# Orders of steps of their own for fill and drain of a software-pipelined audio tower, in place of the loop's order with holes

### What does this kernel compute?

```python
h = tok(x)                              # 9-tap convolution to 64 features over the patch norm, gated: (128, 117, 64)
h = h + attn0(layernorm(h))             # 8 heads of linear causal attention
h = h + ffn0(layernorm(h))              # shared MLP + top 2 of 4 experts (3 layers)
h = h + attn1(layernorm(h))             # windowed softmax attention, 8 heads, windows of 64
h = h + ffn1(layernorm(h))              # top 2 of 16 experts, with a layernorm on its output

def _L0_attn_ref(s, Q, E):
    qs = jnp.einsum('bti,hij->bhtj', s, Q)
    Omega = jnp.einsum('bhtj,buj->bhtu', qs, s) * jnp.tril(jnp.ones((n_t, n_t)))
    es = jnp.einsum('hij,buj->bhui', E, s)
    return jnp.einsum('bhtu,bhui->bti', Omega, es)

def _L1_ffn_ref(x, gate_w, gate_b, w1, b1, w2, b2, gamma, beta):
    topk_vals, topk_idx = jax.lax.top_k(x @ gate_w + gate_b, 2)
    topk_w = jax.nn.softmax(topk_vals, axis=-1)
    h = jax.nn.relu(jnp.einsum('bsh,ehf->bsef', x, w1) + b1)
    expert_out = jnp.einsum('bsef,efh->bseh', h, w2) + b2
    sel = jnp.take_along_axis(expert_out, topk_idx[:, :, :, None], axis=2)
    y = x + jnp.sum(topk_w[..., None] * sel, axis=2)
    return (y - mean(y)) / jnp.sqrt(var(y) + 1e-5) * gamma + beta
```

### Which lines change?

Two tables are added, one for the fill and one for the drain, which name each step with its group: `A.load.0@2` is that step for group 2, and in the drain `@-1` is the last group. They hold the same steps as the iterations written out before, for each engine in an order of its own; the place of `late` is in the table of the fill too. The table of the loop is as it was. The diff, cut to parts of the tables and the code that walks them:

```diff
+FILL = {
+    "sp": (
+        "A.load.0@0 A.load.0@1 A.load.0@2 A.load.0@3 C.spread.0@0 A.load.0@4 C.spread.0@1 A.load.0@5 E.keep.0@0 "
+        "E.spread.0@0 E.spread.1@0 C.spread.0@2 A.load.0@6 E.keep.0@1 E.spread.0@1 C.spread.0@3 E.spread.1@1 "
+        "E.keep.0@2 E.spread.0@2 A.load.0@7 E.spread.1@2 C.spread.0@4 F.store.0@0"),
+    "pe": (
+        "A.load.0@0 A.power.0@0 A.conv.0@0 A.out.0@0 A.load.0@1 A.power.0@1 B.feat.0@0 A.conv.0@1 B.query.0@0 "
+        "A.out.0@1 B.query.1@0 A.load.0@2 B.omega.0@0 B.zed.0@0 B.omega.1@0 B.zed.1@0 B.omega.2@0 B.zed.2@0 "
+        "B.omega.3@0 B.zed.3@0 A.power.0@2 B.r.0@0 B.out.0@0 B.feat.0@1 A.conv.0@2 B.query.0@1 A.out.0@2 "
+        "B.query.1@1 B.omega.0@1 B.zed.0@1 B.omega.1@1 C.feat.0@0 B.zed.1@1 C.gate.0@0 B.omega.2@1 B.zed.2@1 "
+        "B.omega.3@1 B.zed.3@1 B.r.0@1 B.out.0@1 C.h1.0@0 C.rows.0@0 C.h1.1@0 A.load.0@3 C.hs.0@0 C.h2.0@0 "
+        "C.h2.1@0 A.power.0@3 C.h2s.0@0 A.conv.0@3 C.mlp.0@0 C.out.0@0 B.feat.0@2 A.out.0@3 B.query.0@2 "
+        "C.feat.0@1 B.query.1@2 D.feat.0@0 B.omega.0@2 D.qk.0@0 B.zed.0@2 C.gate.0@1 B.omega.1@2 B.zed.1@2 "
+        "D.v.0@0 B.omega.2@2 D.score.0@0 B.zed.2@2 B.omega.3@2 D.score.1@0 B.zed.3@2 D.flip.0@0 B.r.0@2 B.out.0@2 "
+        "D.mix.0@0 C.h1.0@1 C.rows.0@1 D.score.2@0 D.flip.1@0 C.h1.1@1 D.mix.1@0 A.load.0@4 C.hs.0@1 D.score.3@0 "
...
+    "dve": (
+        "A.load.0@0 A.low.0@0 A.power.0@0 A.gate.0@0 A.fold.0@0 A.load.0@1 A.out.0@0 B.center.0@0 B.var.0@0 "
+        "A.low.0@1 B.scale.0@0 A.power.0@1 A.fold.0@1 A.gate.0@1 A.out.0@1 B.center.0@1 A.load.0@2 B.omega.0@0 "
+        "B.omega.1@0 A.low.0@2 B.omega.2@0 B.omega.3@0 late A.power.0@2 B.var.0@1 B.scale.0@1 B.out.0@0 "
+        "C.center.0@0 A.gate.0@2 A.fold.0@2 C.var.0@0 C.scale.0@0 A.out.0@2 B.omega.0@1 B.omega.1@1 C.gate.0@0 "
...
+DRAIN = {
...
+    "pe": (
...
+        "E.out.5@-3 E.rows.0@-2 E.in.7@-3 D.flip.0@-1 D.score.1@-1 D.mix.0@-1 E.out.6@-3 D.score.2@-1 D.flip.1@-1 "
+        "E.out.7@-3 D.mix.1@-1 E.fold.0@-3 D.flip.2@-1 D.score.3@-1 E.in.0@-2 D.mix.2@-1 E.in.1@-2 D.flip.3@-1 "
+        "E.in.2@-2 D.mix.3@-1 E.out.0@-2 E.out.1@-2 D.project.0@-1 E.in.3@-2 D.out.0@-1 E.out.2@-2 E.out.3@-2 "
+        "E.in.4@-2 E.feat.0@-1 E.in.5@-2 E.gate.0@-1 E.in.6@-2 E.out.4@-2 E.out.5@-2 E.rows.0@-1 E.out.6@-2 "
+        "E.in.7@-2 E.out.7@-2 E.fold.0@-2 E.in.0@-1 E.in.1@-1 E.out.0@-1 E.in.2@-1 E.out.1@-1 E.in.3@-1 "
+        "E.out.2@-1 E.in.4@-1 E.out.3@-1 E.in.5@-1 E.out.4@-1 E.in.6@-1 E.out.5@-1 E.in.7@-1 E.out.6@-1 "
+        "E.out.7@-1 E.fold.0@-1"),
...
+    "dve": (
...
+        "E.weights.0@-2 D.score.0@-1 D.score.1@-1 D.mix.0@-1 D.score.2@-1 E.sum.0@-3 D.mix.1@-1 E.mul.0@-2 "
+        "E.mul.1@-2 E.mul.2@-2 D.score.3@-1 D.mix.2@-1 F.var.0@-3 E.mul.3@-2 F.scale.0@-3 D.mix.3@-1 E.mul.4@-2 "
+        "E.mul.5@-2 D.out.0@-1 E.center.0@-1 E.var.0@-1 E.scale.0@-1 E.mul.6@-2 E.top.0@-1 E.weights.0@-1 "
+        "E.mul.7@-2 E.sum.0@-2 F.var.0@-2 E.mul.0@-1 E.mul.1@-1 E.mul.2@-1 E.mul.3@-1 F.scale.0@-2 E.mul.4@-1 "
+        "E.mul.5@-1 E.mul.6@-1 E.mul.7@-1 E.sum.0@-1 F.var.0@-1 F.scale.0@-1"),
...
@@ -373,14 +556,19 @@
                 for stage, step, k, lag in schedule(name, it):
                     steps[stage + "." + step](Group(eng, it, lag, known), k)
 
-            for t in range(STAGES):
-                iteration(t)
-                if t == 1 and late:
-                    late()
+            def listed(words, base):
+                for word in words.split():
+                    if word == "late":
+                        late()
+                        continue
+                    word, g = word.split("@")
+                    stage, step, k = word.split(".")
+                    steps[stage + "." + step](Group(eng, base + int(g), 0, {}), int(k))
+
+            listed(FILL[name], 0)
             with eng.Fori(STAGES, NG) as it:
                 iteration(it)
-            for t in range(NG, NG + STAGES - 1):
-                iteration(t)
+            listed(DRAIN[name], NG)
```

More of the change, by code:

```diff
@@ L111 @@
 STAGES = 1 + max(int(word.split("+")[1]) for words in ORDER.values() for word in words.split())
+FILL = {
[32 rows of a table added]
+    "act": (
[23 rows of a table added]
+    "dve": (
[25 rows of a table added]
+    "pool": (
[4 rows of a table added]
+}
+DRAIN = {
[36 rows of a table added]
+    "act": (
[22 rows of a table added]
+    "dve": (
[24 rows of a table added]
+    "pool": (
[4 rows of a table added]
+}
 def schedule(name, it):
```

### What does the profiler show before the change?

One profiled execution on the slowest core, in us unless ns is written; L12 is line 12 of the kernel. 1 busy time (PEld: TensorE's weight loads), 2 busy tenths in 40 slices (PEclk: granted clock), 3 DMA queues, 4 the chain that ended last, 5 costly groups with the idle time before them and its releaser, 6 DMA issues.

```text
span 1845.1 us, 40736 instructions
## 1 busy us (share of the span) xinstructions
PE 1750.1 (95%) x13216; PEld 897.1 (49%) x13216; DVE 1235.2 (67%) x3335; ACT 1013.9 (55%) x1956; POOL 415.5 (23%) x431
## 2 busy tenths in 40 slices
PE   4678899999999999999999999999999999999886
PEld 2234445555555455555554555555555555544431
DVE  3235667777777777777777777777777777776652
ACT  2134465565555655656566566665665666555542
POOL 1001112222122222221222222212222222122221
PEclk8659899999999999999999999999999999999997
DMA  2000221212222212122221222222212122222222
GB/s 95 6 17 17 60 51 35 63 39 61 62 62 62 45 41 56 43 62 62 62 62 39 46 51 48 62 62 62 60 36 51 46 53 62 57 58 57 58 46 51
DMA packets 82247, 95.46 MB, mean 52 GB/s; under 512 B 23952, under 2 KB 81680, under 8 KB 82064
## 3 DMA queue, kind: packets, MB, share of 16 engines
q1 hardware_dynamic: 82192, 94.76, 22.5%
HBM read 89.70 MB, written 5.03 MB: 51 GB/s over the span
## 4 chain that ended last, share of the span: by engine, by line
PE 80%; issue 13%; POOL 3%; DVE 2%; ACT 2%; POOLq 1%; DMA 0%; DVEq 0%; SPq 0%; ACTq 0%
PE p_in L709 10%; PE p_out L724 9%; PE p_bc L546 6%; PE p_conv L485 6%; PE p_bc L553 6%; PE p_win L662 6%; PE p_bc L536 3%; PE p_win L680 3%; PE p_bc L595 3%; PE p_win L670 3%; PE p_bc L561 3%; PE p_bc L635 3%; PE p_bc L618 3%; PE p_conv L502 1%; PE p_win L663 1%
## 5 line engine op out<-in xcount | busy, mean ns | idle before, releaser
L938 ACT ACTIVATE hid_e<-p_in 128x936 f32<-128x936 f32 x256 | 242.8, 948 | 99.1 <-PE p_in L709 88.8
L709 PE MATMUL p_in<-scaled,plain 64*128 64x468 f32 x1024 | 268.1, 586 | 9.2 <-ACT hid_e L938 4.2
L724 PE MATMUL p_out<-hid_e,plain 128*64 128x468 f32 x1024 | 252.5, 573 | 0.0
L1060 DVE TENSOR_TENSOR omega<-p_bc,plain 117x936 f32<-117x936 f32 x128 | 144.9, 1132 | 124.2 <-PE p_bc L546 120.9
L1216 POOL TENSOR_TENSOR rstdF<-varF,minus_half 117x4 f32<-117x4 f32 x32 | 32.9, 1027 | 856.2 <-DVE varF L1043 856.2
L1168 DVE TENSOR_TENSOR scaled<-featsE,w_allE 128x468 f32<-128x468 f32 x256 | 173.7, 689 | 15.9 <-issue 6.0
L1147 DVE TENSOR_REDUCE neg_max<-p_win 128x8 f32<-128x512 f32 x128 | 88.1, 688 | 95.6 <-PE p_win L663 95.3
L553 PE MATMUL p_bc<-omega,normedB 117*64 117x468 f32 x512 | 132.9, 598 | 13.5 <-DVE omega L1060 13.5
L546 PE MATMUL p_bc<-queries,featsB 64*117 64x468 f32 x512 | 138.3, 616 | 7.8 <-ACT zed L837 6.3
L1222 POOL TENSOR_TENSOR k_head<-k_win,plain 128x512 f32<-128x512 f32 x128 | 132.2, 1061 | 55.3 <-ACT k_win L901 55.3
L662 PE MATMUL p_win<-k_head,q_bd 128*128 128x512 f32 x256 | 139.3, 626 | 0.0
(11 more groups left out here) (207 smaller groups left out, 3279.4 us busy)
## 6 DMA issues: line engine op xcount, KB each, us to landing
w_allE<-w_dramE SPq DMA_DIRECT2D x128, 468.0 KB, 6.2
w_allC<-w_dramC SPq DMA_DIRECT2D x128, 117.0 KB
x_in<-x_dram SPq DMA_DIRECT2D x32, 250.0 KB
out_dram<-y_out SPq DMA_DIRECT2D x32, 117.0 KB
plain<-plain_dram SPq DMA_DIRECT2D x1, 2175.0 KB, 11.7
w_dramE<-w_rowsE SPq DMA_DIRECT2D x32, 29.2 KB, 1.8
w_biasE<-w_dramE SPq DMA_DIRECT2D x32, 29.2 KB, 6.0
h_all<-last_dram SPq DMA_DIRECT2D x1, 520.0 KB, 12.2
```

The costliest lines, as they stand in the source:

```text
L709: last = mm(e_in[i][:, 0:N], pl("w1e", j * 128, 128, rows), scaled[j % 4][rows, :], start=True, stop=True)
L724: last = mm(p_out[rows, 0:N], pl("w2e", e * F, F), hid_e[j % 2][:, i * N:(i + 1) * N], start=(j == 0), stop=(j == NPAIR - 1))
L938: fn(hid_e[j % 2][:, :].rearrange("p (i n) -> p i n", i=2), p_in[:, :].rearrange("p (i c) -> p i c", i=2)[:, :, 0:N], ACT.Relu).then_inc(e ...
L1060: v.tensor_tensor(omega[tok, :].rearrange("u (q p t) -> u q p t", q=2, p=NP0), p_bc[tok, :].rearrange("u (q c) -> u q c", q=2)[:, :, 0:N]. ...
```

### How long did it take before?

| what | value |
|---|---|
| time, median of 3 runs | 1848.15 us (1843.04 to 1851.21) |
| the profiled execution | 1847.07 us, span 1845.1 us |
| TensorE busy | 1750.1 us (95%) |
| VectorE busy | 1235.2 us (67%) |
| ScalarE busy | 1013.9 us (55%) |
| GpSimd busy | 415.5 us (23%) |
| TensorE busy, tenths in 40 slices | 4678899999999999999999999999999999999886 |
| granted clock, tenths in 40 slices | 8659899999999999999999999999999999999997 |

### Faster or slower?

Run time went down by 0.99%.

The kernel with the two tables takes 1830.67 us (median of 6 runs, 1825.85 to 1834.78), the kernel before 1850.16 us in the same comparison: a ratio of 0.9901, 95% interval 0.9879 to 0.9923, so about 1% less: 18 us by the ratio, 19.5 by the medians. The profiled execution took 1825.85 us (span 1824.0), that of before 1847.07 us. TensorE was busy for 1742.7 us (96%); TensorE's instructions are the same in number, and the 7 us less go with the higher clock.

What follows compares the result with a forecast made beforehand. TensorE was taken to bound the loop, with nothing to gain there, and each group's own chain of dependent steps the fill and drain. The terms 4 + 4 + 3 + 5 + 5 = 21 us gave 1827 us, range 1810 to 1842.

Steps and rivals of the forecast that it cites:

- The late weight preparation: Fill, VectorE: moved behind omega of group 0 and the low part of group 2's input, it saves about 4 us.
- Group 2's input before group 0's omega: Fill, TensorE: turning this input earlier, with group 1's features ahead of group 2's convolution, saves about 4 us of x_lo waits.
- The clock: Fill: a somewhat denser TensorE may recover the full clock earlier, counted as 5 us.
- Other work in later gaps: Fill: other work put into gaps after group 0's omega ping-pong may take back 3 us.
- The drain: Last groups: the 4.2 us wait for scaled features shrinks by 2, neighbours' steps in its shadow give about 3; 5 us.
- The strongest way to the other side: In-order engines blocked by early-placed steps keep TensorE at half clock another 40 us: costs 20 against 16 gained, 1852 us.

### Why was the prediction right, and where its terms were off?

The forecast was 1827 us, 21 us less, in the range 1810 to 1842; 1830.67 us came, 18 to 20 less. The main cause of the measured gain is the new order of the start of the fill, the first 90 us, where each group's own chain sets the time: with it alone, and everything behind it and the drain as before, the kernel took 1831.08 us against 1848.42. It acted in two ways, less waiting and, with that, a higher clock of TensorE (0.77 and 0.72 instead of 0.66 and 0.56 in 40 to 80 and 80 to 140 us). Two steps of the forecast failed: the drain, put at 5 us, gave nothing, and the early move of group 2's input was priced from a wait that another move removes.

**The late weight preparation, forecast 4 us: right.** VectorE did it ahead of the low part of group 1's input (x_lo), with TensorE waiting; behind group 0's omega steps it lies beside TensorE's last zed and r. Moving it alone gave 4.95 us by the medians and 3.7 by the ratio, and putting it back into the new start cost 4.4 us, with TensorE's longest wait for x_lo back from 2.9 to 6.9 us. The chain of waits after shows x_lo of group 1 at 22.52 us instead of 26.96; 1.4 us of that are the first input, which landed earlier in this execution, and 3.1 the new order:

```profile
22.52 0.69 DVE x_lo L1182
```

**Group 2's input before group 0's omega, forecast 4 us: right in direction, wrong in its wait, and much too small.** The forecast took the x_lo waits, 9.6 us, less 4.5 for the preparation, and gave most of the rest to this move. But moving the preparation alone left 4.2 us of these waits, 1.4 for each of three groups, and the kernel after still has 4.3 of them in two: what this move took from them is group 2's 1.4 us. With this move and the others of the start (group 0's features ahead of group 1's convolution, VectorE's and ScalarE's order), but the preparation in its old place, the kernel took 1835.47 us, 13 us less than before; how the 13 us divide among these moves is open. Two things happened in it. First, TensorE's own timeline behind r of group 0 is shorter. These are the lines of the kernel before, then after:

```profile
65.01 0.77 PE L568 MATMUL p_bc<-plain,resultB 128*117 128x128 f32 x2 [0.47 <-ACT resultB L844]
65.58 0.99 PE L470 MATMUL p_conv<-plain,x_in 125*128 125x125 f32 x4
67.96 0.37 PE L476 MATMUL p_conv<-sq_sum,plain 125*117 125x4 f32 x2 [1.39 <-DVE x_lo L994]
...
75.41 1.06 PE L536 MATMUL p_bc<-featsB,plain 64*128 64x468 f32 x4 [1.36 <-ACT featsB L794]
```
```profile
58.10 0.64 PE L756 MATMUL p_bc<-plain,resultB 128*117 128x128 f32 x2 [0.47 <-ACT resultB L1032]
59.35 0.56 PE L690 MATMUL p_bc<-plain,normedB 117*64 117x117 f32 x4 [0.61 <-DVE h_all L1256]
...
63.13 1.05 PE L724 MATMUL p_bc<-featsB,plain 64*128 64x468 f32 x4
```

From turning group 0's result to group 1's first query it was 10.4 us and is 5.0: the input's turn, its split and the wait for features have gone, since the features now come ahead of the convolution and their copy runs under it. That is 5.4 us, of which 1.8 are the convolution itself, which took 5.1 us before and 3.3 after, at another clock. Second, and not in that term, the chain behind it ran at another clock: from group 1's first query at 75.4 us the old order took 26.8 us to r of group 1, with the clock at 0.50 from 80 to 124 us; the new one, from 63.1 us, 20.5 us, at 0.99 until 82 us.

**The clock, forecast 5 us: right in direction, its size not settled.** Over the runs of each kernel, executions with more time at the lower level (1.2 GHz) are slower: 0.32 us for each us at it (a line through the 43 runs of the six kernels without filler, each kernel about its own mean; correlation 0.94). The kernel before had 120.5 us at the lower level on average, the one after 101.8, which gives 18.7 × 0.32 = 6 us. With filler matmuls (useless ones put into TensorE's waits), which brought the clock of 40 to 140 us to 1.00 in both orders, the two are 5.5 us apart (1822.35 and 1816.9); if the filler costs both the same, up to 13 or 14 of the 18 to 20 us need the clock. Between 6 and 14 us the runs don't decide; waits and clock can't be added up cleanly, since a shorter wait is what changes the clock. The Trainium skill says, in "TensorE: Matmul & The Clock Gate", section "HAM oscillation — how this bites in real kernels", that waits between bursts of matmuls throttle TensorE again, so that the next burst starts cold. This case's traces agree: with filler in the waits of the kernel before, the clock of 40 to 140 us was 1.00 instead of 0.60, and 36.9 us of added work took 20.6 us off the time. No long wait was needed for it: in the kernel after, the clock fell at 82 us though no wait since 58 us was over 1.2 us.

**Other work in later gaps, forecast 3 us: not shown.** The whole change and its start alone stand at 0.9901 and 0.9917 of the time before, with intervals of a quarter of a per cent on each side. TensorE's waits for omega fell by 2 us, from 13.5 (13.6 with the start alone) to 11.5, but none of it arrives in the loop: counted from the first matmul, the fold of group 25 starts at 1562.7 us in the profiled executions of both.

**The drain, forecast 5 us: wrong, it gave nothing.** With the old drain and the new fill the kernel took 1831.0 us, with both new 1830.67. From the fold of group 25, at the end of the loop, to the end of the kernel it was 253.3 us before and 253.6 after. The forecast took the wait for the last group's scaled features to shrink by 2 us, and steps of its neighbours to give 3 in its shadow. The neighbours did give about 3: the fold of the last group but one came 24.4 us ahead of before, where the loop had been 21.5 ahead. But the wait for the scaled features was 3.9 us instead of 4.2, and between 3.9 and 4.2 with the old drain in other kernels, so it did not shrink: VectorE waits there for the expert weights' way through DRAM (2.2 us for their load, up to 1788.35 us). And the 3 us were lost again: from the last group's first expert matmul to its fold TensorE took 26.3 us instead of 22.7, and 3.1 of these 3.6 are one wait that the new order made itself. Its table for the queues puts the store of the fourth group from the end behind all of the last group's expert weights; before, each store went out between them. These lines are from the chain of waits, GpSimd's timeline and TensorE's timeline after:

```profile
1781.28 0.59 SPq L627
...
1784.57 8.36 DMA out_dram<-y_out
1793.06 0.75 POOLq L1420
1793.92 0.75 POOLq L1422
1794.83 0.73 POOL y_out L1423
```
```profile
1793.08 0.73 POOL L1419 TENSOR_TENSOR y_out<-normedF,plain 117x256 f32<-117x256 f32 x1 [23.14 <-DMA out_dram<-y_out]
...
1795.50 1.02 POOL L1404 TENSOR_TENSOR rstdF<-varF,minus_half 117x4 f32<-117x4 f32 x1
```
```profile
1797.13 1.83 PE L912 MATMUL p_out<-hid_e,plain 128*64 128x468 f32 x4 [3.08 <-DVE normedF L1241]
```

The store was issued at 1784.57, behind four loads of weights and one of biases, and landed 8.4 us later; the next store, with no load behind or ahead of it, took 2.1 us. GpSimd could write the one buffer y_out again, for the third group from the end, only then, and as it works in order, the next group's rstd stood behind that; TensorE needs the last layernorm of that group to have left p_out, and waited 3.1 us with the last group's first pair of experts. The kernel after with filler matmuls, which has the same drain, shows this wait too, with 2.3 us, and none of the six with the old drain does. That the store's place is the reason is read from this chain; a table with the store moved back wasn't tried.

**The strongest way to the other side, blocks that keep TensorE at half clock for another 40 us and 1852 us: didn't come.** Time at the lower level, 120.5 us before, was 95 to 102 us in the four kernels with the new start and no filler. Its price for 40 us at half clock, 20 us, was also high: at the measured 0.32 us for each us it would be 13. That a table can block an in-order engine is real, as the store in the drain shows, but there it cost about 3 us.

That the sum came out near the time is in part luck, as two errors cancelled: the drain and the later gaps were forecast at 8 us and gave 0 to 3, while the early move of group 2's input with the clock behind it was forecast at 9, and it gave about 13 together with the other moves of the start.

### What carries over to other kernels?

In the fill of this software pipeline the gain was in the first groups, where little overlaps: look there for one-time work that stands ahead of the chain on an in-order engine, and for inputs that could be prepared in the gaps of the group before. Here the order of the first 90 us gave nearly all of the gain, and the other 1,300 or so entries of the tables nothing that stands out of the noise. Before a wait is given to a move, see which move removes it: most of these x_lo waits went with the late preparation. Price such moves together with TensorE's clock, and try useless matmuls in the waits of the fill, which alone took 20.6 us off the kernel before, about as much as the new orders did, and together with them 26. When an order for the drain is made, give stores from a single buffer the same care as loads, since GpSimd, which fills the buffer, stood still here until the store had landed.

### What was not expected of the hardware?

TensorE stayed at the lower clock for 44 us although it never waited for long. This is the kernel before from 80 to 124 us, first by engines and clock, then its longest waits in that stretch:

```profile
80.00:124.00 44.00, 34.92 (x100) 14.19 (x97) 14.29 (x44) 9.99 (x21) 2.35 (x2) 0.50 0.06 18
```
```profile
PE p_bc L553 <- DVE omega L1060: 3.7, 3, 1.2
PE p_bc L546 <- ACT zed L837: 1.5, 2, 0.8
PE p_bc L595 <- ACT hid L876: 1.0, 1, 1.0
```

It was busy for 34.9 of 44 us, at 0.50, with no wait over 1.2 us. With filler in these gaps it was at 1.00 from 40 to 140 us, with waits of 0.9 us at most. At the full clock the same chain is emptier (15.9 us busy in the 24 us from 58 to 82 us of the kernel after, at 0.99), and fell back at 82 us. So in this kernel the clock was lost, and stayed low, with short pauses alone, in a ping-pong between engines. One program meets this at different places from run to run: with the same fill, the stretch from 66 to 90 us was at 0.84 in one kernel's execution and at 0.51 in another's. This goes with the spread of 5.5 to 11.5 us among the runs of each kernel without filler (correlation of time and time at the lower level 0.94); with filler it was 4.3 to 4.6 us.
